# Elu of the graph attention on GpSimd, and other orders at three stage borders

## What was changed

The elu goes from VectorE to GpSimd, as three operations (min(e^x, 1) - 1; max(x, 0); their sum) instead of two, after the next pair's spread; the turning back (BACK) goes from step 21 to 24. The 32 butterfly steps are spread over 28 pairs and their stores move with them. In the routed FFN `mixed` has two halves and the signs, row transposes and the load of the second weights are in another order. In the cross attention the statistics of graphs 1 to 3 move from before the first tile to the tiles 1 to 12 steps in.

```diff
-        CHUNKS, ROWS, BACK = (9, 11, 13, 15), 14, 21
-        INVERSE, ROW_COPY, DIVIDE, LOW_EXP, ELU = 12, 17, 18, 19, 20
+        CHUNKS, ROWS, BACK = (9, 11, 13, 15), 14, 24
+        INVERSE, ROW_COPY, DIVIDE, LOW_EXP = 12, 17, 18, 19
...
+        SPREAD = 7
...
-                if n % 2 and n // 2 + 1 < B:
+                if n in (1, 2, 4):
                     butterflies.store(sp, n // 2)
                     butterflies.load(sp, n // 2 + 1)
...
+            def elu(pair):
+                layer, graph = SEGMENTS[pair // GP]
+                target = hidden_t[:, graph % 2, pair % GP, :] if layer == 0 else head_out[:, pair % 2, :]
+                pool.wait_ge(low_exp, pair + 1)
+                pool.tensor_scalar(low[:, :], low[:, :], 1.0, -1.0, ALU.min, ALU.add).then_inc(low_ready, 1)
+                pool.tensor_scalar(head_out[:, pair % 2, :], head_out[:, pair % 2, :], 0.0, None, ALU.max
+                                   ).then_inc(low_ready, 1)
+                pool.wait_ge(low_ready, 2 * pair + 2)
+                pool.tensor_tensor(target, head_out[:, pair % 2, :], low[:, :], ALU.add).then_inc(elu_ready, 1)
+
+            def after_elu(pair):
+                s, at = divmod(pair, SPREAD)
+                for n in range(at + (at > 3), at + (at > 2) + 1):
+                    if s < B:
+                        butterflies.step(pool, s, n)
+
             for pair in range(PAIRS):
                 pool.wait_ge(rsum_ready, pair + 1)
...
-                pool.wait_ge(elu_ready, pair + 1)
-                butterflies.step(pool, pair // butterflies.STEPS, pair % butterflies.STEPS)
+                if pair:
+                    elu(pair - 1)
+                    after_elu(pair - 1)
+            elu(PAIRS - 1)
...
-            def elu(pair):
-                layer, graph = SEGMENTS[pair // GP]
-                target = hidden_t[:, graph % 2, pair % GP, :] if layer == 0 else head_out[:, pair % 2, :]
-                dve.wait_ge(low_exp, pair + 1)
-                dve.tensor_scalar(low[:, :], low[:, :], 1.0, -1.0, ALU.min, ALU.add).then_inc(low_ready, 1)
-                dve.wait_ge(low_ready, pair + 1)
-                dve.tensor_tensor(target, head_out[:, pair % 2, :], low[:, :], ALU.max).then_inc(elu_ready, 1)
...
-                if (i - ELU) % PT == 0 and 0 <= (i - ELU) // PT < PAIRS:
-                    elu((i - ELU) // PT)
...
-        self.mixed = sb("d_mixed", [P, self.K, D])
+        self.mixed = sb("d_mixed", [P, 2, self.K, D])
...
-        else:
-            act.wait_ge(self.stored, 16 * g)
+        if g >= 2:
+            act.wait_ge(self.stored[g % 2], 16 * (g // 2))
...
             down_weights.matmuls(pe, 0)
             rows(0)
-            down_weights.matmuls(pe, 1)
             rows(1)
-            down_weights.matmuls(pe, 2)
+            for g in range(1, 4):
+                down_weights.matmuls(pe, g)
             gather(0)
-            down_weights.matmuls(pe, 3)
             gather(1)
...
+            down_weights.sign(act, 0)
             normalize(0)
-            down_weights.sign(act, 0)
             normalize(1)
+            for g in range(1, 4):
+                down_weights.sign(act, g)
             act.dma_start(ffn_w2[:, :, :], d["ffn_w2"]).then_inc(w2_loaded, 16)
-            down_weights.sign(act, 1)
             add_y(0)
-            down_weights.sign(act, 2)
             copy_picks(0)
-            down_weights.sign(act, 3)
             add_y(1)
...
-                    if j == -6:
+                    if j == T - NT + 2:
                         root(1, slice(NT, T))
...
-                    if -9 <= j < -6:
-                        own_statistics(slice(NT * (j + 10), NT * (j + 11)))
-                    if j == -6:
+                    if 1 <= j <= T - NT:
+                        own_statistics(slice(NT + j - 1, NT + j))
+                    if j == T - NT + 1:
                         variances(1, others)
-                    if j == -4:
+                    if j == T - NT + 3:
                         inverse_roots(1, others)
```

More of the change, by code:

```diff
@@ L629, in __init__ @@
         self.turned = sb("d_turned", [P, 2, self.K, D])
-        self.mixed = sb("d_mixed", [P, self.K, D])
+        self.mixed = sb("d_mixed", [P, 2, self.K, D])
         self.hadamard, self.signs = sb("d_hadamard", [P, P]), sb("d_signs", [P, KF])
         self.small_loaded, self.loaded = sem("d_small_loaded"), [sem("d_loaded0"), sem("d_loaded1")]
-        self.filled, self.signed, self.stored = sem("d_filled"), sem("d_signed"), sem("d_stored")
+        self.filled, self.signed = sem("d_filled"), sem("d_signed")
+        self.stored = [sem("d_stored0"), sem("d_stored1")]
     def load_small(self, sp):
@@ L646, in store @@
         sp.wait_ge(self.signed, self.K * (g + 1))
-        sp.dma_start(self.target[:, g * self.K:(g + 1) * self.K, :], self.mixed[:, :, :]).then_inc(self.stored, 16)
+        sp.dma_start(self.target[:, g * self.K:(g + 1) * self.K, :], self.mixed[:, g % 2, :, :]
+                     ).then_inc(self.stored[g % 2], 16)
     def group(self, g):
@@ L664, in sign @@
             act.wait_ge(self.small_loaded, 32)
-        else:
-            act.wait_ge(self.stored, 16 * g)
+        if g >= 2:
+            act.wait_ge(self.stored[g % 2], 16 * (g // 2))
         for k in self.group(g):
             act.wait_ge(self.filled, k + 1)
-            act.activation(self.mixed[:, k % self.K, :], self.ps[k % 2][:, :], ACT.Copy,
+            act.activation(self.mixed[:, g % 2, k % self.K, :], self.ps[k % 2][:, :], ACT.Copy,
                            scale=self.signs[:, k:k + 1]).then_inc(self.signed, 1)
@@ L741, in _ @@
                 down_weights.store(sp, g)
-            sp.wait_ge(down_weights.stored, 64)
+            for n in range(2):
+                sp.wait_ge(down_weights.stored[n], 32)
         @block.tensor
```

## The computation

```python
def gat_layer(x, adj, W, a_self, a_neigh, b):       # 8 heads of 64
    feat = jnp.einsum('nf,hfo->hno', x, W)
    attn_self = jnp.einsum('hno,ho->hn', feat, a_self)
    attn_neigh = jnp.einsum('hno,ho->hn', feat, a_neigh)
    e = jax.nn.leaky_relu(attn_self[:, :, None] + attn_neigh[:, None, :], 0.2)
    e = e + MASK_VAL * (1.0 - adj)[None, :, :]
    alpha = jax.nn.softmax(e, axis=-1)
    out = jnp.einsum('hnm,hmo->hno', alpha, feat) + b[:, None, :]
    return jax.nn.elu(jnp.transpose(out, (1, 0, 2)).reshape(out.shape[1], -1))
...
x = x + graph_attention(ctx_512, layernorm(x), ...)  # two gat layers for each graph
x = x + routed_ffn(layernorm(x), ...)                # top 128 rows by a logit, gelu FFN, softmax weights
x = x + latent_cross_attention(layernorm(x), ctx_512, ...)
x = x + hadamard_gated_ffn(layernorm(x), ...)        # its down weights go through a Walsh-Hadamard transform
```

## Baseline

| | |
|---|---|
| time, median of 3 | 2200.98 us (2200.76 to 2206.19) |
| the profiled execution | 2202.53 us, span 2200.7 us |
| TensorE busy | 1932.2 us, 88% |
| VectorE busy | 1354.6 us, 62% |
| ScalarE busy | 982.3 us, 45% |
| GpSimd busy | 680.9 us, 31% |

### Its profile

One profiled execution on the slowest core, in us unless ns is written; L12 is line 12 of the kernel. 1 busy time (PEld: TensorE's weight loads), 2 busy tenths in 40 slices (PEclk: granted clock), 3 DMA queues, 4 the chain that ended last, 5 costly groups with the idle time before them and its releaser, 6 DMA issues. The chain is left out here.

```text
span 2200.7 us, 25742 instructions
## 1 busy us (share of the span) xinstructions
PE 1932.2 (88%) x9052; PEld 1401.5 (64%) x9052; DVE 1354.6 (62%) x2773; ACT 982.3 (45%) x2080; POOL 680.9 (31%) x460
## 2 busy tenths in 40 slices
PE   5788877888628858999999999999679999999998
PEld 4445444444317447777888888888447777777776
DVE  6866798767761346676777777777663433434334
ACT  4766676766534025555555555555332212122121
POOL 0112122121300024454565556555302222322222
PEclk7999999999969969999999999999889999999999
DMA  7001001010061155554555554554100000000002
GB/s 258 17 13 52 12 1 52 13 48 6 1 220 63 42 152 154 167 169 128 152 159 149 142 168 131 164 146 115 50 15 21 23 29 15 29 16 28 29 1 77
DMA packets 73581, 177.53 MB, mean 81 GB/s; under 512 B 8304, under 2 KB 34160, under 8 KB 67696
## 3 DMA queue, kind: packets, MB, share of 16 engines
q1 hardware_dynamic: 70656, 166.13, 25.4%
q10 hardware_dynamic: 2800, 9.77, 1.2%
HBM read 98.80 MB, written 26.74 MB: 57 GB/s over the span
## 5 line engine op out<-in xcount | busy, mean ns | idle before, releaser
L1175 POOL TENSOR_SCALAR x_expo<-x_expo,x_rsums 128x512 f32<-128x512 f32 x256 | 400.6, 1572 | 346.7 <-DVE x_rsums L1419 346.1
L1325 ACT ACTIVATE x_expo<-x_score_ps,x_neg_max 128x512 f32<-128x512 f32 x256 | 176.5, 689 | 207.6 <-DVE x_neg_max L1414 207.5
L399 ACT ACTIVATE g_expo<-g_expo,g_neg_max 128x512 f32<-128x512 f32 x256 | 183.9, 718 | 134.4 <-DVE g_neg_max L559 133.8
L306 PEld LDWEIGHTS g_turn_ps<-ident,g_expo 128*128 128x128 f32 x1024 | 116.9, 147 | 186.8 <-DVE g_probs_t L498 142.5
L1830 DVE SCALAR_TENSOR_TENSOR f_z<-f_up_ps,f_scale_now,f_silu 128x512 f32<-128x512 f32 x64 | 48.0, 750 | 303.1 <-PE f_up_ps L1679 294.7
L306 PE MATMUL g_turn_ps<-ident,g_expo 128*128 128x128 f32 x1024 | 173.2, 296 | 64.9 <-DVE g_probs_t L498 59.3
L1628 POOL TENSOR_TENSOR f_z_low<-f_z,f_z_high 128x512 fp32r<-128x512 f32 x64 | 83.4, 1303 | 455.5 <-ACT f_z_high L1755 455.5
L1465 DVE TENSOR_TENSOR x_probs_low<-x_turn_ps,x_probs_high 128x512 fp32r<-128x512 f32 x256 | 176.5, 689 | 63.7 <-ACT x_probs_high L1358 63.2
L1414 DVE TENSOR_REDUCE x_neg_max<-x_score_ps 128x1 f32<-128x512 f32 x256 | 169.8, 685 | 43.4 <-PE x_score_ps L1188 41.7
L1262 PE MATMUL x_out_ps<-x_o_now,x_latent_high 128*128 128x512 f32 x512 | 192.5, 417 | 4.3 <-DVE x_res L1479 2.3
L1837 DVE TENSOR_TENSOR x_res<-x_res,f_down_ps 128x512 f32<-128x512 f32 x256 | 172.0, 685 | 29.2 <-PE f_down_ps L1690 28.7
(11 more groups left out here) (210 smaller groups left out, 4086.8 us busy)
## 6 DMA issues: line engine op xcount, KB each, us to landing
x_k_stack<-x_k_made SPq DMA_DIRECT2D x128, 256.0 KB, 4.8
x_o_now<-o_split SPq DMA_DIRECT2D x24, 1024.0 KB, 4.9
x_q_stack<-x_q_made SPq DMA_DIRECT2D x128, 128.0 KB, 2.4
x_w_now<-w_split SPq DMA_DIRECT2D x24, 640.0 KB, 4.1
o_split<-x_o_now SPq DMA_DIRECT2D x8, 1024.0 KB, 7.7
f_raw<-in_up_gate SPq DMA_DIRECT2D x16, 512.0 KB, 3.7
w_split<-x_w_now SPq DMA_DIRECT2D x8, 640.0 KB, 4.9
x_res<-in_x SPq DMA_DIRECT2D x4, 1024.0 KB, 14.8
```

Source lines behind the costliest of these rows:

```text
L306: last = pe.transpose(out[:, c * P:(c + 1) * P], expo[:, i % NE, c * P:(c + 1) * P], ident[:, :])
L399: act.activation(expo[:, n % NE, :], expo[:, n % NE, :], ACT.Exp, bias=neg_max[:, n % 8:n % 8 + 1], scale=-1.0, accum_out=sums[:, n // PT ...
L1175: pool.tensor_scalar(expo[:, n % NE, :], expo[:, n % NE, :], rsums[:, n % 8:n % 8 + 1], None, ALU.mult).then_inc(probs_ready, 1)
L1325: act.activation(expo[:, n % NE, :], score_ps[n % 2][:, :], ACT.Exp, bias=neg_max[:, n % 8:n % 8 + 1], accum_out=sums[:, n % 8:n % 8 + 1]) ...
```

## Forecast, written ahead of the run

In the graph attention no engine was taken as full, VectorE and TensorE handing tiles to each other. Gains of 20 + 6 + 11 = 37 us gave 2164 us, range 2144 to 2184.

## Timing with the edit

Run time went down by 1.7%.

| | before | after |
|---|---|---|
| time, median | 2203.59 us (2200.76 to 2206.28, 4 runs) | 2164.43 us (2163.3 to 2167.62, 4 runs) |
| ratio to before | | 0.9825, 95% interval 0.9805 to 0.9845 |

What follows compares the result with a forecast made beforehand.

Steps and rivals of the forecast that it cites:

- The elu's 34 us of VectorE time give about 20 us back: Graph attention: all 1.07 us per head pair returns where VectorE sets the pace, part where TensorE does; estimated 20 us.
- GpSimd pays more for the elu, off the path: Graph attention: GpSimd's three elu operations need about 4.5 us; some 4 us are spare before ScalarE wants the buffer back.
- The border to the routed FFN saves 6 us: Graph attention to routed FFN: butterfly work ends earlier, removing a 10.87 us VectorE wait, but the elu tail grows; 6 us saved.
- Both terms of the border: Graph attention's end: last butterfly, scaling and store end four pairs earlier; the last elu takes 3.4 us more as tail.
- The routed FFN saves 11 us: Routed FFN: two buffers, rows first and the big weight load later save 11 us.
- The reading of ScalarE's wait of 13.49 us: Routed FFN: ScalarE waited 13.49 us for the signed weights' store; TensorE, in order behind it, gave the second half's rows late.
- The cross attention: net nothing: Cross attention: moved statistics save about 1 us at the start, but the square root adds two ScalarE table loads; net nothing.
- The strongest way to the slow side: Graph attention: late GpSimd delays ScalarE's row copy and VectorE's divide some 2 us per pair; 2248 us; slower had chance 0.04.

## Looking back

### Why the prediction was right, and where it was not

The kernel got 39 us faster, and 37 us had been forecast. Its causes, each with the number that shows it: GpSimd's new order, with the spread of the inverse sums ahead of the butterflies and the butterflies spaced to end earlier, 7.1 us in the graph attention and 10.5 us at its end; the routed FFN's order, second buffer and later load, 12.3 us; less work for VectorE in the graph attention, 14.2 us, less 3.6 us of longer tail; about 3 us lost in the cross attention. The 7.1 and 14.2 us come from one trace a side, and three traces with the same graph attention spread from 517.9 to 526.0 us, so each may be off by some us. For GpSimd's order the kernel's time bears it out: with it alone changed the kernel took 17.4 us less, and 7.1 and 10.5 make 17.6. That the total came within 2 us of the forecast is luck in part: a gain that had not been forecast and a loss that had not been forecast nearly cancelled.

**The elu's 34 us of VectorE time give about 20 us back.** The mechanism held: where VectorE set the pace a pair lost 1.09 us (13.42 to 12.33), where TensorE did with the layer-1 features it lost nothing (21.49 and 21.48). The graph attention up to its last exponential became 21.3 us shorter, but the forecast put 20 us down to the elu alone. With GpSimd's order alone changed, 7.1 us had already gone, and 14.2 is the elu's. This is the term that was mis-sized: it gave 22.3 us in the 25 pairs without masks, took back 5.5 in the six with them (the next point), and 2.6 after the last spread, where ScalarE waited 6.1 us for the elu of the last pair but one. A gain that the forecast had not named filled the gap: in the kernel before, some spreads of inverse sums came late behind a butterfly, as at pair 8, where TensorE stood 2.44 us behind the 4.5 us scaling.

**GpSimd pays more for the elu, off the path.** This step failed. In 25 of the 31 pairs it is so: 4.7 us for the elu were covered (4.5 had been estimated), and ScalarE never waited for it before the end. But in the six pairs in which VectorE makes the masks of two graphs, two groups of its operations from SBUF to SBUF took 0.97 us each, where they had taken 0.42 and 0.52. Moving the elu lengthened these six pairs by 5.5 us, though it took six elus from VectorE, and with the butterflies cut to 128x128 they became 13.0 us shorter and the kernel 14.4 us faster. The mask operations stood beside both: of the ten that took over 0.7 us in these pairs of the changed kernel, eight overlap a butterfly or the scaling, and two only operations of the elu. The operations that slowed are not in the elu at all; the forecast costed only what moved.

The Trainium skill, page "SBUF — State Buffer", section "Who interferes with whom", says that GpSimd's only SBUF ports are VectorE's second pair, that a VectorE instruction in a performance mode with two ports contends for them, as one with two SBUF inputs does with a GpSimd instruction that reads SBUF, and that whichever is issued second waits for the first. The trace agrees: a mask operation started inside GpSimd's 4.51 us scaling and ended 0.28 us behind it, after 3.79 us instead of 0.54, and another 0.29 us behind a butterfly, after 2.60 instead of 0.48. That the mask operations run in such a mode is shown by this wait only. With the elu put back on VectorE, its operation on two SBUF tiles took 0.98 us instead of 0.69 when it started 0.26 us into a GpSimd copy.

**The border to the routed FFN saves 6 us.** Measured 6.9: 10.5 from the butterflies that end earlier (with their old spacing put back the kernel took 9.8 us more), less 3.6 for the elu as the tail. The new spacing has its price too: with the old one the six mask pairs took 4.0 us less. Both terms of the border were in the forecast, and both were near; the 2.6 us that the elu of the pair before it costs ahead of this border were not.

**The routed FFN saves 11 us.** Measured 12.3, and 11.5 of the stage's time came back with the old order, the single buffer and the early load. The reading of ScalarE's wait of 13.49 us was right: it ended at a store, and TensorE, in order behind it, held the rows of the second half, which now come 28.7 us into the stage instead of 45.7.

**The cross attention: net nothing.** Measured 2.6 us slower in the two traces, and 3.0 between the means of all eight. The two table loads were foreseen, 2.56 us of ScalarE, and their price was set to the 1 us that the earlier start brings (in these two traces the first score matmul came 0.8 us earlier in the stage). The time of a run does not tell 3 us apart, and what in the moved statistics costs it is not shown.

**The strongest way to the slow side**, that ScalarE and VectorE wait for GpSimd's elu in every pair, did not come: ScalarE's copy waited for it once, 6.1 us, at the end.

### What to carry to other kernels

Before work goes to GpSimd, look at what VectorE runs beside it, not only at how long the work takes: here six pairs with plain SBUF-to-SBUF operations took back a quarter of what the other 25 gave. A service that others wait for (here the spread) goes ahead of background work on the same engine, and background work is spaced so that its last step and its store end before the stage does; this gave nearly 18 of the 39 us and needs no engine to work less. Where an engine waits for a store, look at who stands behind that engine: the 13 us at ScalarE became a late start of the second half on TensorE.

### What the hardware showed unexpectedly

Slower mask operations cost more than their own time. In the mask pairs VectorE's busy time differed by 9.0 us between full and cut butterflies, the stretch by 13.0. After TensorE had stood 1.84 and 1.83 us in two gaps close together, twelve matmuls took 2.83 us instead of 1.55, at a granted clock of 0.50, which is 1.2 GHz. The clock is not set by GpSimd alone, though: with the elu on VectorE the first of these pairs ran at 0.77. Nor is it the same in every execution: the same instructions of the graph attention took 517.9 and 526.0 us in two traces, and the first pair 15.87 us at 1.00 and 18.42 at 0.81.
